# Values in five units across batches, and router logits through four column groups and one transpose

### Which function is being tuned?

```python
q = query @ Wq.T + bq;  k = key @ Wk.T + bk;  v = value @ Wv.T + bv
scores = q k^T * scale + attn_mask, padded keys at -inf
x = x + tanh(g_xattn) * (softmax(scores) v) @ Wo.T + bo            # query = layernorm(x)
xt = layernorm(x)
shared = sum over 2 of gelu(xt @ up.T) @ down.T
probs = softmax(xt @ router_w.T);  topk_p, topk_i = top_k(probs, 4)
routed = sum over the 4 chosen of topk_p * gelu(xt @ up_e.T) @ down_e.T
x = x + tanh(g_ffn) * (shared + routed)
```

### Which lines change?

Values were made per batch pair: eight units of two products of 77 rows. They are now made over the 1232 context rows at once, in five units of two chunks of up to 128 rows, and stored by chunk. The router's logits were made with the tokens as weights and 16 columns; now the router's matrix, padded to 32 columns, is the weights, and the four token tiles go to four groups of 32 output partitions; ScalarE copies the result to SBUF and one transpose (the new step RT) turns it back for VectorE. Products that read the normed rows (U, DU) wait for them by name. All times in DUE, and so all orders and bank assignments, are new.

```diff
-V_UNITS = B // BPG
+V_ROWS = 2 * P
+V_UNITS = -(-CTX // V_ROWS)
 VB = 2
...
+RW = P // TILES
...
 DUE = {
     "PE": {
-        "K": (859, 999, 1933, 2147, 2534, 3734,),
-        "V": (1139, 1414, 2361, 3383, 3874, 5264, 5790, 6007,),
+        "K": (708, 848, 1595, 1735, 2196, 2336,),
+        "V": (1076, 1949, 2476, 2693, 3155,),
...
-        "R": (7745, 12259, 15875, 19916, 23838, 30523, 37902, 44468,),
+        "R": (7021, 11251, 14553, 17833, 22735, 31066, 36436, 43269,),
+        "RT": (7218, 11504, 14871, 18148, 22925, 31737, 36611, 43811,),
...
-        v_scr = dram("v_scr", [V_UNITS, S, 2 * E])
+        v_scr = dram("v_scr", [CTX, E])
...
+        def value_chunks(i):
+
+            return [(r0, min(P, CTX - r0), j) for j, r0 in enumerate(range(V_ROWS * i, min(V_ROWS * (i + 1), CTX), P))]
...
             def store_values(i):
                 wait_free(sp, ("V", (i,)))
-                sp.dma_start(v_scr[i], v_st[0:S, i % VB, :]).then_inc(v_stored[i % VB], 16)
+                for r0, n, j in value_chunks(i):
+                    sp.dma_start(v_scr[r0:r0 + n, :], v_st[0:n, i % VB, j * E:(j + 1) * E]).then_inc(v_stored[i % VB], 16)
...
-                sp.wait_ge(v_stored[i % VB], 16 * (i // VB + 1))
-                v_b = v_scr[i][:, j * E:(j + 1) * E].rearrange("s (c d) -> s c d", c=C)
+                for i in range(b * S // V_ROWS, (b * S + S - 1) // V_ROWS + 1):
+                    sp.wait_ge(v_stored[i % VB], 32 * (i // VB + 1))
+                v_b = v_scr[b * S:(b + 1) * S, :].rearrange("s (c d) -> s c d", c=C)
...
+            def take_logits(n):
+                u = ("R", (n,))
+                if n == 0:
+                    for i in range(V_UNITS):
+                        wait_free(act, ("V", (i,)))
+                wait_full(act, u)
+                nc.scalar.activation(lg_t[:, :], bank(u)[:, 0:P], ACT.Copy).then_inc(bank_free[BANK[u]], 1)
...
             def shift_logits(n):
-                u = ("R", (n,))
-                lg = bank(u)[:, 0:TILES * N_ROUTED].rearrange("p (t n) -> p t n", t=TILES)
+                u = ("RT", (n,))
+                lg = bank(u)[:, 0:P].rearrange("p (t n) -> p t n", t=TILES)[:, :, 0:N_ROUTED]
...
-                for j in range(2):
-                    b = 2 * i + j
-                    mm = whole(bank(u)[0:S, j * E:(j + 1) * E],
-                               [(ctx_t[:, c, b * S:(b + 1) * S], w_half(w_kv, 1, c, 0, E)) for c in range(C)])
+                for r0, n, j in value_chunks(i):
+                    mm = whole(bank(u)[0:n, j * E:(j + 1) * E],
+                               [(ctx_t[:, c, r0:r0 + n], w_half(w_kv, 1, c, 0, E)) for c in range(C)])
...
-                for t in range(TILES):
-                    mm = whole(bank(u)[:, t * N_ROUTED:(t + 1) * N_ROUTED],
-                               [(x2_t[:, c, t * P:(t + 1) * P], w_rt[:, c * N_ROUTED:(c + 1) * N_ROUTED])
-                                for c in range(C)])
+                for c in range(C):
+                    for t in range(TILES):
+                        mm = nc.tensor.matmul(bank(u)[RW * t:RW * t + RW, 0:P], w_rt[:, RW * c:RW * c + RW],
+                                              x2_t[:, c, t * P:(t + 1) * P], start=c == 0, stop=c == C - 1)
                 mm.then_inc(bank_full[BANK[u]], 1)
+
+            def transpose_logits(n):
+                u = ("RT", (n,))
+                refill(u)
+                wait_free(pe, ("R", (n,)))
+                nc.tensor.transpose(bank(u)[:, 0:P], lg_t[:, :], ident[:, :]).then_inc(bank_full[BANK[u]], 1)
...
             def shared_up(n, i):
...
+                for j in range(BPG):
+                    wait_free(pe, ("X2", (n, j)))
```

More of the change, by code:

```diff
@@ L90 @@
 TABLE_STEPS = 18
+RW = P // TILES
 DUE = {
     "PE": {
[42 rows of a table removed]
-        "TURN": (24726, 24859, 24995, 25756, 25800, 26339, 26797, 26841, 27700, 27744, 28818, 29189, 29233, 29888,
[9 rows of a table removed]
-        "DOWN": (25131, 25396, 26060, 26383, 26478, 26885, 27510, 27605, 28145, 28410, 29701, 30336, 30703, 31301,
[4 rows of a table removed]
[43 rows of a table added]
+        "TURN": (23526, 23614, 24015, 24059, 24644, 24780, 25011, 25242, 25799, 25843, 26210, 26276, 27097, 27423,
[9 rows of a table added]
+        "DOWN": (24148, 24413, 24824, 25055, 25286, 25517, 25612, 25887, 26666, 27141, 27236, 27882, 28113, 28605,
[4 rows of a table added]
@@ L154 @@
     },
     "ACT": {
[L156 to L161, removed]
[15 rows of a table removed]
-        "REXP": (8097, 12562, 16222, 20304, 24337, 30981, 38317, 44734,),
@@ L178 @@
-        "U": (8243, 8522, 13095, 13547, 16675, 17659, 20667, 21568, 24519, 26151, 32306, 34492, 39785, 40273, 45164,
-            45852,),
-        "DU": (47927, 50520, 52426, 53789, 54418, 54591, 55112, 55285, 55806, 55979, 56500, 56673, 57194, 57367,
-            57888, 58061,),
-        "TURN": (24798, 24937, 25067, 26037, 26094, 26432, 26876, 26933, 27772, 27829, 28890, 29648, 30294, 30513,
[9 rows of a table removed]
-        "DOWN": (25424, 26211, 26601, 27633, 28438, 30041, 31001, 31985, 32534, 34109, 35162, 36038, 37320, 38337,
-            39099, 40669, 41503, 42205, 42832, 43555, 44404, 45224, 45592, 46226, 47031, 47666, 48345, 48899, 49618,
-            50211, 50710, 51346, 52070, 52705, 53254, 53884,),
+        "K": (876, 1016, 2561, 2621, 7040, 7100,),
@@ new lines @@
+        "XT": (1076, 1126, 4015, 4065, 7730, 7780, 11210, 11260, 15632, 15682, 19533, 19583, 25494, 26238, 32706,
+            32856,),
+        "Q": (1450, 1623, 4581, 4702, 8166, 8306, 11532, 11725, 16088, 16261, 19876, 20049, 26521, 26694, 33478,
+            33651,),
+        "EXP": (2225, 2681, 2945, 3153, 3599, 3807, 4115, 4323, 5321, 5579, 5843, 6101, 6547, 6755, 7830, 8422, 9005,
[16 rows of a table added]
+        "REXP": (7411, 11610, 15021, 18340, 23053, 32047, 36819, 44091,),
+        "U": (7482, 7670, 11963, 12587, 15238, 15426, 18451, 19233, 22626, 22814, 32252, 32796, 37672, 37910, 44031,
+            44342,),
@@ new lines @@
+        "DU": (47698, 48425, 49682, 51732, 51905, 52252, 52773, 52946, 53380, 53640, 54074, 54334, 54855, 55028,
+            55549, 55722,),
+        "TURN": (23598, 23711, 24159, 24216, 24722, 24852, 25083, 25314, 25871, 25928, 26288, 26380, 27169, 27617,
[9 rows of a table added]
+        "DOWN": (24441, 24947, 25409, 25735, 26959, 27842, 28844, 28929, 29762, 30816, 31962, 32531, 33975, 35744,
+            36480, 37439, 38693, 40073, 40789, 41468, 42193, 42699, 43205, 43703, 44743, 45025, 45925, 46475, 47107,
+            47481, 48160, 48659, 49421, 50236, 50693, 51285,),
@@ L195 @@
     },
     "DVE": {
[3 rows of a table removed]
-        "MASK": (1118, 5832, 9534, 12312, 17019, 21863, 25670, 35037,),
-        "ROWS": (1418, 3527, 10148, 14522, 18708, 23672, 29247, 36052,),
[9 rows of a table removed]
-        "MAX": (2339, 2415, 2655, 2731, 3306, 3382, 5595, 5671, 6236, 6312, 7597, 7673, 8910, 8986, 9226, 9302, 9996,
[14 rows of a table removed]
-        "GATE": (8153, 12590, 16268, 20337, 24378, 31009, 38345, 44921,),
-        "IDX": (8565, 13140, 16759, 20793, 24878, 31744, 38760,),
-        "W": (9378, 9456, 13852, 14025, 18056, 18229, 22364, 22442, 27989, 28750, 35248, 35465, 41012, 43864, 46488,
-            47292,),
@@ L230 @@
-        "DW": (49169, 50101, 50933, 51348, 52880, 53385, 54063, 54245, 54678, 54766, 54854, 54942, 55480, 55568,
-            55656, 55744, 56142, 56230, 56318, 56406, 56804, 56892, 56980, 57068, 57466, 57554, 57642, 57730, 58148,
-            58236, 58324, 58412,),
-        "TABLE": (21129, 39107,),
-        "STAGE": (24042, 24320, 25138, 25391, 25612, 26336, 26621, 26825, 27446, 27680, 28081, 28173, 29377, 29955,
[4 rows of a table removed]
-        "DOWN": (25525, 26534, 27008, 27738, 28533, 30459, 31424, 32269, 33775, 34491, 35965, 36507, 37930, 39020,
-            40372, 41107, 41996, 42458, 43107, 44139, 44771, 45528, 46173, 46766, 47631, 48232, 48620, 49004, 49801,
-            50615, 51028, 51621, 52165, 52975, 53480, 54158,),
@@ L242 @@
-        "SUM": (45251, 45615, 45792, 46018, 47066, 47476, 47795, 48077, 49257, 49534, 49888, 50391, 51990, 52252,
-            52668, 53219, 55099, 55325, 55832, 55987, 56494, 56649, 57156, 57311, 57818, 57973, 58500, 58655,),
+        "V": (1277, 2217, 2684, 3078, 3990,),
+        "LN1": (379, 2753, 6892, 10414, 14762, 18726, 24700, 26824,),
+        "LN1B": (680, 3463, 7213, 10837, 15379, 19266, 25140, 32077,),
+        "MASK": (820, 4059, 8010, 10977, 14577, 20337, 23026, 33652,),
+        "ROWS": (1443, 2948, 9606, 13970, 17856, 22846, 25918, 34274,),
[9 rows of a table added]
@@ new lines @@
+        "MAX": (2141, 2368, 2444, 2608, 3311, 3387, 3838, 3914, 5237, 5389, 5683, 5806, 6131, 6207, 7485, 8230, 8921,
[14 rows of a table added]
+        "GATE": (7561, 11638, 15049, 18396, 23490, 32293, 37004, 44330,),
+        "IDX": (8306, 12119, 15597, 19006, 24219, 33191, 37504,),
```

(102 more changed lines are left out.)

### What did one profiled run look like?

One profiled execution on the slowest core, in us unless ns is written; L12 is line 12 of the kernel. 1 busy time (PEld: TensorE's weight loads), 2 busy tenths in 40 slices (PEclk: granted clock), 3 DMA queues, 4 the chain that ended last, 5 costly groups with the idle time before them and its releaser, 6 DMA issues.

```text
span 594.0 us, 12088 instructions
## 1 busy us (share of the span) xinstructions
PE 546.0 (92%) x3636; PEld 448.6 (76%) x3636; DVE 404.4 (68%) x1290; ACT 381.7 (64%) x979; POOL 279.0 (47%) x287
## 2 busy tenths in 40 slices
PE   4989998799899799789988999999999899999995
PEld 2567767688677677678778879898898778887663
DVE  3556589776874888677367635877445676775888
ACT  1483778774776778868478997899855445453210
POOL 2001006505707417208776677547777477777000
PEclk9989999899879989999999999999999999999999
DMA  7339534524524527976767456457965899891764
GB/s 221 98 57 347 166 89 132 159 63 133 155 60 145 140 65 83 242 233 185 231 189 233 132 174 206 133 176 73 290 186 165 294 363 345 282 332 35 274 232 167
DMA packets 97975, 108.16 MB, mean 182 GB/s; under 512 B 42724, under 2 KB 85228, under 8 KB 97240
## 3 DMA queue, kind: packets, MB, share of 16 engines
q1 hardware_dynamic: 85624, 77.88, 45.7%
q0 software_dynamic: 12288, 29.51, 14.7%
HBM read 56.29 MB, written 48.55 MB: 177 GB/s over the span
## 4 chain that ended last, share of the span: by engine, by line
PE 53%; POOL 12%; issue 10%; DVE 8%; SPq 8%; DMA 6%; ACT 3%; DVEq 0%; POOLq 0%
PE bank L1275 33%; POOL ys L1248 7%; PE bank L1493 6%; POOL xs L1238 4%; PE bank L1445 4%; PE bank L1351 3%; PE bank L1467 3%; SPq L581 2%; DMA x_in<-in_x 2%; SPq L627 2%; PE bank L1339 2%; SPq L592 2%; ACT soft L774 2%; DVE st L896 1%; DMA soft<-ys 1%
## 5 line engine op out<-in xcount | busy, mean ns | idle before, releaser
L1248 POOL DMA_INDIRECT ys<-y_sb,early x144 | 147.1, 1022 | 59.1 <-issue 37.5
L1238 POOL DMA_INDIRECT xs<-xrow,slot x112 | 109.1, 974 | 104.0 <-DVE slot L1065 72.2
L774 ACT ACTIVATE soft<-soft,nmx 128x77 f32<-128x77 f32 x512 | 133.9, 349 | 25.6 <-DVE nmx L945 25.3
L1275 PE MATMUL bank<-v_blk,soft 128*128 128x136 f32 x640 | 84.4, 289 | 1.8 <-ACT soft L781 1.7
L1275 PEld LDWEIGHTS bank<-v_blk,soft 128*128 128x128 f32 x640 | 80.5, 197 | 5.8 <-issue 5.5
L1275 PEld LDWEIGHTS bank<-x_t,w_up 128*128 128x128 f32 x576 | 71.5, 192 | 8.0 <-issue 6.3
L1493 PE MATMUL bank<-w_ffn,hid 128*128 x288 | 74.7, 390 | 1.6 <-issue 1.3
L1275 PE MATMUL bank<-x_t,w_up 128*128 128x128 f32 x576 | 73.6, 276 | 2.6 <-DVE w_up L1155 2.6
L1230 POOL TENSOR_TENSOR rstd<-ve,neg_half 128x2 f32<-128x2 f32 (+1 forms) x24 | 20.1, 838 | 106.4 <-DVE ve L903 106.2
L1155 DVE COPY w_up<-w_ffn 128x256 f32 x144 | 38.6, 311 | 32.9 <-PE bank L1275 25.0
L1493 PEld LDWEIGHTS bank<-w_ffn,hid 128*128 128x128 f32 x288 | 51.2, 192 | 12.3 <-issue 6.9
(11 more groups left out here) (113 smaller groups left out, 824.7 us busy)
## 6 DMA issues: line engine op xcount, KB each, us to landing
early<-xs SPq DMA_DIRECT2D x144, 129.0 KB, 2.5
soft<-ys SPq DMA_DIRECT2D x28, 640.0 KB, 5.9
xrow<-xrow SPq DMA_DIRECT2D x28, 384.0 KB, 3.7
xs<-in_pad SPq DMA_DIRECT2D x34, 129.0 KB
x_in<-in_x SPq DMA_DIRECT2D x8, 512.0 KB, 4.5
w_ffn<-in_wffn SPq DMA_DIRECT2D x1, 4096.0 KB, 13.6
ys<-x_res SPq DMA_DIRECT2D x7, 512.0 KB, 3.4
out_rows<-xn SPq DMA_DIRECT2D x28, 128.0 KB, 2.1
```

What stands on the lines that cost most here:

```text
L774: last = nc.scalar.activation(s, s, ACT.Exp, bias=nmx[:, r, HPC * c + h:HPC * c + h + 1])
L1238: nc.gpsimd.indirect_dma_start(xs[s][:, :], bass.IndirectOffsetOnAxis(ap=slot[:, n % 2, t, k:k + 1], axis=0), xrow[:, n % 2, t, k, :], Non ...
L1248: nc.gpsimd.indirect_dma_start(ys[s][:, :], bass.IndirectOffsetOnAxis(ap=xg[:, q % XG, b, E:E + 1].bitcast(U32), axis=0), y_sb[:, q % YR, ...
L1275: mm = nc.tensor.matmul(dst, lhs, rhs, start=k == 0, stop=k == len(pairs) - 1)
```

### How fast was the old version?

| | |
|---|---|
| median of 3 runs | 594.2 us |
| the profiled execution's own time | 595.8 us |
| its span | 594.0 us |
| TensorE busy | 546.0 us (92%) |
| VectorE busy | 404.4 us (68%) |
| ScalarE busy | 381.7 us (64%) |
| GpSimd busy | 279.0 us (47%) |
| granted TensorE clock, mean | 0.978 of full speed |

### Faster or slower?

Run time went up by 2.0%.

The changed kernel takes 606.16 us (median of 4 runs) against 593.17 us before: a ratio of 1.0203 (95% interval 1.0137 to 1.0268). The kernel is slower, by 1.4% to 2.7%, where 578 us had been forecast. Its profiled execution took 605.08 us, with a span of 603.3 us.

The account below looks back on a forecast made before the run. TensorE, busy for 92% of the span and 53% of the chain that ended last, was taken as the bound. 594.2 - 5.7 (values) - 9 (router) + 1.5 (router chain) - 2 (order) = 579; likeliest 578 us, range 565 to 592.

Parts of the forecast that it names:

- Storing and loading values stays off the chain after the first batches: Moving values to and from DRAM was claimed not to lengthen the critical chain after the first batches; no time counted.
- The values, 5.7 us off TensorE: Value products on TensorE: 64 records become 40, so 24 go at 0.24 us each, saving 5.7 us.
- The router, about 9 us off TensorE: Router products on TensorE: 16.0 us becomes about 6 us in four column groups, plus 1.2 us of transposes.
- The longer router chain, 1 to 2 us: Router logits on their way to VectorE: an added ScalarE copy and transpose, counted as a 1 to 2 us loss.
- The way to a slower result: Router on TensorE: column groups run one after another and the longer chain is exposed, giving 602 us; chance of slower 0.09.
- The new order, a gain of 2 us with a wide error: All instruction orders change, so TensorE's 48 us of idle can shrink or grow; a 2 us gain was taken.
- the sum of 579 us: Whole kernel: 594.2 us less values and router savings, plus the longer router chain, less the order gain.

### Why was the prediction wrong?

**The main cause: the loads of the value blocks became slow to issue.** The new layout of the stored values, [1232, 256] in place of [8, 77, 512], lets the source of each load fold into 154 even runs, unlike its destination of 77 x 2 halves. A load then holds SyncE's queue for 795 ns at the median instead of 353, and the 192 loads take 155.2 us of a queue that works them off one after another, instead of 85.3. With the stored rows moved 272 floats apart, and no other difference, the changed kernel took 575.16 us, 0.9605 of the kernel before, where as changed it stood at 1.0203. With the folded source alone put into the old kernel, that took 634.23 us against 596.53. And in the kernel before, the single-row loads, folded there too, took 0.65 us where 77 rows took 0.35. The loads read no slower: their 64-byte packets took 10.5 to 10.6 ns each in all four kernels.

**The step that failed** was the sentence "Storing and loading values stays off the chain after the first batches". No row stood behind it. The diff changes the source of 192 loads, and the sum has no term for them, as if the same count and bytes had to cost the same. The kernel before already had SyncE's queue at 8% of the chain that ended last, so a doubling there could not be counted as hidden. In the changed kernel it is 15%, and TensorE waits 11.6 us for value blocks where it had not waited for any.

**The values, 5.7 us off TensorE: right.** Eight units of 77-row products became five units of up to 128 rows; measured 15.3 to 9.8 us, 5.5 us less. (With the rows 272 floats apart the same 40 records took 11.4 us, as they ran longer there.)

**The router, about 9 us off TensorE: right, a little large.** Four column groups beside one another brought 128 records from 16.0 to 5.6 us, as the scores with their four row groups had suggested (about 6 us). The eight transposes cost 2.3 us where 1.2 was counted. Saved: 8.1 us. The Trainium skill ("TensorEngine Tiling (Array Packing)", section "When to Use Tiling") says that weights of at most 32 columns allow four tiles side by side; the trace agrees, with 5.6 / 128 = 0.044 us for a 128-column record against 0.128 us on the full array.

**The longer router chain, 1 to 2 us: small, as counted, but no such loss is shown.** A ScalarE copy and a transpose were added to it. VectorE's wait for the logits went from 5.5 us to 6.5 us, but fell to 4.7 us with the rows 272 apart, and TensorE did not sit idle before the eight transposes. The ScalarE copy took 0.275 us.

**The way to a slower result was the wrong one.** It was to be column groups that run one after another, with the router's chain exposed, at 602 us. That the time came out near that was luck: the groups did overlap, and the router's work fell by 8.1 us.

**The new order, a gain of 2 us with a wide error.** With the slow loads mended, the span fell from 594.0 to 572.1 us: TensorE's busy time by 15.7 us (546.0 to 530.3) and its idle time by 6.2 us (48.0 to 41.8). The median was 575.16 us, 21.4 us under the 596.53 beside it where 15 had been counted, so the sum of 579 us was not far from what the change is worth without its layout. Order and router chain together had been counted as a gain of 0.5 us, where the idle time fell by 6.2; no run took the two apart.

**How 68 us of queue became some 30 us.** With rows 272 apart the 192 loads hold the queue for 87.0 us, in the changed kernel for 155.2, 68.2 us more. From the one to the other the span grew by 603.3 - 572.1 = 31.2 us; the rest, then, fell where nothing waited for the queue. Of the 31.2 us, 20.8 are TensorE's idle time (62.6 against 41.8) and 10.4 its busy time (540.7 against 530.3), for the very same 3620 records. The windows of the first 130 us (busy us of TensorE, its weight loads, VectorE, ScalarE, GpSimd, then the granted clock, DMA share, GB/s), of the changed kernel and of the one with rows 272 apart:

```profile
0.00:130.00 130.00, 101.78 (x682) 78.60 (x683) 74.66 (x218) 74.75 (x230) 24.35 (x29) 0.92 0.47 141
```

```profile
0.00:130.00 130.00, 113.12 (x790) 85.64 (x790) 87.93 (x279) 87.84 (x269) 26.99 (x31) 0.97 0.52 153
```

With the blocks late, TensorE gets 682 records done in this stretch against 790, the other engines fall behind with it, and its granted clock is 0.92 of full speed on the mean instead of 0.97. Over the whole span the clock was 0.963 against 0.983, which goes with the 10.4 us more of busy time for unchanged work.

### What carries over to other kernels?

When a scratch tensor gets a new layout, read the loads from it as the program will build them: a source whose steps happen to line up folds into another shape than its destination, and here that more than doubled the time to issue each load. A padding of 16 floats per row took it away and turned a loss of 2% into a gain of 4%. Check, too, which loads a line of a view covers before resting on it: the time to landing in the view of one tile can be that of other loads into the same tile. Before calling transfers free because their bytes are unchanged, look at the issuing queue's share of the chain that ended last and at the time of one issue, and add up all the issues (median times count would have said 85 us more here, the sum of the records says 70).

### What did the runs show of the hardware that was not expected?

The time that SyncE's queue spends on starting one small load went with the form of its access pattern more than with its bytes or packets: 353 ns at the median of 192 loads of up to 77 rows when all but 16 of them had both source and destination as rows x 2 x 16 (at row steps of 512 and of 272 floats), 795 ns with the source folded to twice the rows x 16, in two kernels with different orders. In the kernel before, the 16 loads of one row, 2 x 1 x 16 in the source against 1 x 2 x 16 in the destination, took 0.65 us at the median, longer than those of 77 rows with 0.35 us. The transfer itself did not follow: the 64-byte packets of these loads took 10.5 to 10.6 ns each on the mean in all four kernels.

The Trainium skill ("DMA: Bandwidth & Descriptors", section "Issuing engines are not separate DMA queues") says that the sequencer's time to start a DMA is usually small beside the DMA itself. No run here gives the time to landing of these loads, so the two can't be set side by side; but the time to start them was not small beside the kernel: a block of 12 folded loads held the queue for 9.95 us and of unfolded ones for 4.92, and the kernel took 606.16 us with the first and 575.16 with the second.
